# Values projected with the tokens stationary and placed by transfers

**Profiler page.** One profiled execution on the slowest core, in us unless ns is written; L12 is line 12 of the kernel. 1 busy time (PEld: TensorE's weight loads), 2 busy tenths in 40 slices (PEclk: granted clock), 3 DMA queues, 4 the chain that ended last, 5 costly groups with the idle time before them and its releaser, 6 DMA issues.

```text
span 12127.2 us, 234845 instructions
## 1 busy us (share of the span) xinstructions
PE 10076.8 (83%) x93442; PEld 7659.3 (63%) x93442; DVE 8382.0 (69%) x12233; ACT 7232.8 (60%) x12225; POOL 3142.1 (26%) x1549
## 2 busy tenths in 40 slices
PE   5888888888888888888888888888888888888887
PEld 4666666666666666666666666666666666666666
DVE  5677676676766767767667677676776766767666
ACT  4556665566655666555665556665566655666555
POOL 1222222232222322222222222232222222322223
PEclk9999999999999999999999999999999999999999
DMA  1100111001110011100111100111001110011100
GB/s 37 29 15 15 29 29 29 18 13 29 29 29 21 9 29 29 29 25 5 29 29 29 29 8 22 29 29 29 15 15 29 29 29 16 15 29 29 29 15 15
DMA packets 614470, 287.81 MB, mean 24 GB/s; under 512 B 544656, under 2 KB 547728, under 8 KB 613264
## 3 DMA queue, kind: packets, MB, share of 16 engines
q1 hardware_dynamic: 539536, 136.91, 5.6%
q10 hardware_dynamic: 73728, 134.25, 2.9%
HBM read 136.87 MB, written 134.22 MB: 22 GB/s over the span
## 4 chain that ended last, share of the span: by engine, by line
issue 34%; PE 30%; DVE 16%; ACT 10%; POOL 8%; ACTq 1%; SPq 0%; DVEq 0%; DMA 0%; POOLq 0%
PE large L692 7%; POOL pr L1395 5%; DVE qm L1242 5%; PE large L768 4%; ACT vt L912 3%; PE large L532 3%; DVE bn L1123 2%; PE large L630 2%; PE large L683 2%; PE large L696 2%; ACT pr L967 1%; PE large L553 1%; DVE g L1283 1%; DVE mx L1224 1%; PE large L543 1%
## 5 line engine op out<-in xcount | busy, mean ns | idle before, releaser
L1395 POOL TENSOR_TENSOR pr<-pr 128x1024 bf16<-128x1024 f32 x1024 | 2019.9, 1973 | 6724.1 <-ACT pr L967 6711.3
L692 PE MATMUL large<-qm,ks 128*128 128x256 f32 x8192 | 2733.8, 435 | 87.1 <-issue 87.1
L1242 DVE TENSOR_SCALAR qm<-qs,head 64x512 f32<-64x512 f32 x2048 | 1477.2, 779 | 998.2 <-PE large L696 736.7
L967 ACT ACTIVATE pr<-large 128x1024 f32<-128x1024 f32 x1024 | 1050.4, 1026 | 1503.2 <-PE large L696 1489.7
L692 PEld LDWEIGHTS large<-qm,ks 128*128 128x128 f32 x8192 | 1361.3, 209 | 140.0 <-issue 118.1
L1224 DVE TENSOR_REDUCE mx<-large 128x16 f32<-128x1024 f32 x1024 | 1206.5, 1220 | 311.7 <-PE large L630 297.8
L630 PE MATMUL large<-ks,qm 128*128 128x128 bf16 x8192 | 680.4, 241 | 886.6 <-issue 454.8
L912 ACT ACTIVATE vt<-small 64x128 bf16<-64x128 bf16 x4096 | 1117.1, 273 | 292.1 <-PE small L664 202.7
L696 PEld LDWEIGHTS large<-mt,pick 128*128 128x128 bf16 x8192 | 843.6, 103 | 682.0 <-issue 114.5
L696 PE MATMUL large<-mt,pick 128*128 128x128 bf16 x8192 | 1176.7, 227 | 0.0
L630 PEld LDWEIGHTS large<-ks,qm 128*128 128x128 bf16 x8192 | 571.3, 108 | 941.0 <-issue 845.0
(11 more groups left out here) (137 smaller groups left out, 18938.9 us busy)
## 6 DMA issues: line engine op xcount, KB each, us to landing
gfo<-x SPq DMA_DIRECT2D x512, 256.0 KB, 3.9
out<-planes ACTq DMA_DIRECT2D x512, 256.0 KB, 2.2
qm<-pos_t SPq DMA_DIRECT2D x16, 64.0 KB
ks<-c_eye SPq DMA_DIRECT2D x16, 32.0 KB
xt<-L_conv_W SPq DMA_DIRECT2D x2, 144.0 KB
dft_h<-c_dft_h SPq DMA_DIRECT2D x1, 128.0 KB
inv_h<-c_inv_h SPq DMA_DIRECT2D x1, 128.0 KB
w_p<-proj_t SPq DMA_DIRECT2D x8, 2.0 KB
```

The lines of the kernel that those rows point to most:

```text
L692: nc.tensor.matmul(o, ks[:, u % 2, 4 * s + a, :], qm[:, u % 2, 4 * s + a, :], start=True, stop=False)
L967: act(pr[:, s, :, :], slots.get("st", 2 * u + s)[:, :].rearrange("p (a n) -> p a n", a=4), ACT.Exp)\
L1242: last = v.tensor_scalar(qm[0:64, u % 2, :, h * TOK:(h + 1) * TOK], q, head[:, h:h + 1], None, ALU.mult)
L1395: eng.tensor_tensor(w.bitcast(bf16)[:, 0::2], w, w.bitcast(bf16)[:, 1::2], ALU.subtract)\
```

**Starting point.**

| | before |
|---|---|
| time, median of 3 runs | 12109.98 us (12109.95 to 12117.94) |
| span of the profiled execution | 12127.2 us |
| TensorE (PE) busy | 10076.8 us, 83% |
| VectorE (DVE) busy | 8382.0 us, 69% |
| ScalarE (ACT) busy | 7232.8 us, 60% |
| GpSimd (POOL) busy | 3142.1 us, 26% |
| mean granted TensorE clock | 0.942 of full speed |
| share of the chain of waits | issue 34%, PE 30%, DVE 16%, ACT 10%, POOL 8% |
| image loads (gfo<-x), issue to landing | 3.9 us (median), 512 transfers of 256 KB |

**Task.**

```python
xw = x1.reshape(b, hb, WIN, wb, WIN, half).transpose(0, 1, 3, 2, 4, 5)
xw = xw.reshape(b * hb * wb, WIN * WIN, half)          # windows of 8 x 8 = 64 tokens, half = 32
qkv = jnp.einsum('bnc,dc->bnd', xw, w_qkv) + b_qkv
q, k, v = jnp.split(qkv, 3, axis=-1)
q, k, v = (heads(q), heads(k), heads(v))               # 4 heads of 8 channels
q = q * hc ** (-0.5)
sim = jnp.einsum('bhic,bhjc->bhij', q, k) + pos_emb
attn = jax.nn.softmax(sim, axis=-1)
out = jnp.einsum('bhij,bhjc->bhic', attn, v)
```

**Change tried.** The values are projected the other way round: a copy of the unit's tokens, window by window, is TensorE's stationary operand, and `w_v` streams by with 64 columns, four times, so that the result has the tokens on the partitions. The copy is made by ScalarE (`window`) into the free half of a buffer, for units 0 and 1 of the next image into the weights' buffer `pr`. The eight transposes on TensorE and the eight evictions on ScalarE go. Four transfers per unit on SyncE's queue (`place_v`) carry the values from `vs` to `vt`, each with 64 partitions, whose columns are ordered anew with the ones at both ends. The sub-tile `vs` is now double buffered; its copy and its subtraction have 256 elements per partition instead of 512. The image loads stand in SyncE's program between the placements. The jobs "vt" leave the ring `small`. All other jobs keep their order.

```diff
+VW = 2 + CA
+PVS = PVW + 1
...
-        w_v = sb("w_v", [128, 128])
+        w_v = sb("w_v", [128, 2 * CA])
...
-        vs = sb("vs", [128, 2, PAIRS * TOK], bf16)
+        vs = sb("vs", [128, 2, 2, 4 * 2 * CA], bf16)
...
-        vt = sb("vt", [128, 2, 2, PAIRS, 2, PVW], bf16)
+        vt = sb("vt", [128, 2, 2, PAIRS, 2, VW], bf16)
...
+        win_units = y[:, 0, PAIRS * 2 * CA:PAIRS * 2 * CA + PAIRS * TOK]
+        win_first = [pr[:, r, 0:2, :].rearrange("p a n -> p (a n)") for r in range(2)]
...
+        def placed(sems, img, u):
+
+            return [(s.sem, s.now(img, s.per // PAIRS * (u // 2 + 1))) for s in sems]
...
+            def pixels(j, n):
+
+                if j >= 2:
+                    eng.wait_ge(pe_t1.sem, pe_t1.now(n, j - 1))
+                else:
+                    eng.wait_ge(pe_f1.sem, pe_f1.before(n, 4))
+                for s in range(2):
+                    w0 = s * HALF + 8 * j
+                    dst = piece[:, j % 2, :].rearrange("p (w s c) -> p w s c", w=8, s=2)[:, :, s, :]
+                    eng.dma_start(dst, d["x"][n, :, w0:w0 + 8, :]).then_inc(x_in[j % 2].sem, 16)
+
+            def place_v(u, img):
+
+                r = u % 2
+                eng.wait_ge(dve_v.sem, dve_v.now(img, u + 1))
+                if u >= 2:
+                    eng.sem_inc(sp_gate, 1)
+                    eng.wait_ge(pe_pv.sem, pe_pv.now(img, 2 * u - 2))
+                for b in range(2):
                     for s in range(2):
-                        w0 = s * HALF + 8 * j
-                        dst = piece[:, j % 2, :].rearrange("p (w s c) -> p w s c", w=8, s=2)[:, :, s, :]
-                        eng.dma_start(dst, d["x"][n, :, w0:w0 + 8, :]).then_inc(x_in[j % 2].sem, 16)
-
-            image(0)
-            with eng.Fori(0, B - 1) as i:
-                image(i + 1)
+                        eng.dma_start(vt[s * 64:(s + 1) * 64, r, :, :, s, 1:1 + CA]
+                                      .rearrange("p a (t b) c -> p a t b c", b=2)[:, :, :, b, :],
+                                      vs[b * 64:(b + 1) * 64, r, :, :]
+                                      .rearrange("p a (t s c) -> p a t s c", t=4, s=2)[:, :, :, s, :])\
+                           .then_inc(v_in[r].sem, 16)
+
+            def program(i, layer1, layer0, slots):
+                n = i + 1
+                if layer0:
+                    pixels(0, n)
+                    pixels(1, n)
+                if layer1:
+                    for u in range(UNITS):
+                        if u >= 1 and u + 1 < UNITS and u != MIDDLE + 1:
+                            place_v(u + 1, i)
+                        if layer0:
+                            for j in (*INPUT_AT[u], *INPUT_LATE_AT[u]):
+                                if j + 2 < 8:
+                                    pixels(j + 2, n)
+                        if u == MIDDLE:
+                            place_v(u + 2, i)
+                else:
+                    for j in range(2, 8):
+                        pixels(j, n)
+                if layer0:
+                    for u in range(2):
+                        place_v(u, n)
+
+            run(eng, program)
...
-                    nc.tensor.matmul(p[:, 512:1024], w_v[:, :], cols, start=True, stop=True).then_inc(pe_qkv.sem, 1)
+                    win = win_first[u] if nxt else win_units
+                    eng.wait_ge(act_win.sem, act_win.now(img, u + 1))
+                    for t in range(4):
+                        last = nc.tensor.matmul(p[:, 512 + 64 * t:512 + 64 * (t + 1)], win[:, 128 * t:128 * t + 128],
+                                                w_v[:, :], start=True, stop=True)
+                    last.then_inc(pe_qkv.sem, 1)
...
-                def values(u, img, nxt):
-
-                    eng.wait_ge(*slots.emptied(i, "vt", u, nxt))
-                    p = slots.get("vt", u, nxt)[:, :].bitcast(bf16)
-                    eng.wait_ge(dve_v.sem, dve_v.now(img, u + 1))
-                    for part in range(2):
-                        for t in range(4):
-                            last = nc.tensor.transpose(p[:, (4 * part + t) * 128:(4 * part + t + 1) * 128],
-                                                       vs[:, part, t * 128:(t + 1) * 128], ident_b)
-                    last.then_inc(pe_vt.sem, 1)
...
-                    eng.wait_ge(act_vt.sem, act_vt.now(i, u + 1))
+                    for wait in placed((v_in[u % 2],), i, u):
+                        eng.wait_ge(*wait)
                     eng.wait_ge(pool_rest.sem, pool_rest.now(i, 2 * u + s + 1))
                     for a in range(4):
                         for hp in range(2):
-                            o = p[:, (2 * a + hp) * PVW:(2 * a + hp + 1) * PVW]
+                            o = p[:, (2 * a + hp) * PVS + hp:][:, 0:PVW]
                             words = pr[:, s, a, hp * 128:(hp + 1) * 128].bitcast(bf16)
                             for part in (1, 0):
                                 for vpart in range(2):
-                                    last = nc.tensor.matmul(o, words[:, part::2], vt[:, u % 2, vpart, 4 * s + a, hp, :],
+                                    last = nc.tensor.matmul(o, words[:, part::2],
+                                                            vt[:, u % 2, vpart, 4 * s + a, :, 17 * hp:17 * hp + 17],
                                                             start=(part, vpart) == (1, 0), stop=(part, vpart) == (0, 1))
...
-                        if u + 2 < UNITS:
-                            values(u + 2, i, 0)
...
+                def window(u, img, nxt):
+
+                    if u >= 1:
+                        eng.wait_ge(pe_qkv.sem, pe_qkv.now(img, u - nxt))
+                    cols = g2[:, WIN * (u // 2):WIN * (u // 2 + 1), 64 * (u % 2):64 * (u % 2) + 64]
+                    win = win_first[u] if nxt else win_units
+                    act(win.rearrange("p (n w k) -> p w n k", n=PAIRS, w=WIN),
+                        cols.rearrange("p w (n k) -> p w n k", n=PAIRS), ACT.Copy).then_inc(act_win.sem, 1)
...
-                        eng.wait_ge(pe_vt.sem, pe_vt.now(img, u))
                     p = slots.get("qkv", u, nxt)
                     act(tokens(qs[:, :].rearrange("p (n t) -> p n t", n=PAIRS)), windows(p[0:64, 0:512]),
                         ACT.Identity, bias=b_q[0:64, :], scale=HC ** -0.5)
-                    act(tokens(vs[:, 0, :].rearrange("p (n t) -> p n t", n=PAIRS)),
-                        windows(p[:, 512:1024]), ACT.Copy).then_inc(act_qv.sem, 1)
+                    if u >= 2:
+                        for wait in placed((v_in[u % 2],), img, u - 2):
+                            eng.wait_ge(*wait)
+                    act(vs[:, u % 2, 0, :], p[:, 512:768], ACT.Copy).then_inc(act_qv.sem, 1)
...
-                    eng.wait_ge(pe_vt.sem, pe_vt.now(img, u + 1))
-                    if u >= 2:
-                        eng.wait_ge(pe_pv.sem, pe_pv.now(img, 2 * u - 2))
-                    p = slots.get("vt", u, nxt)[:, :].bitcast(bf16)[:, 0:1024]
-                    p = p.rearrange("p (a t s c) -> p a t s c", a=2, t=4, s=4)
-                    for part in range(2):
-                        o = vt[:, u % 2, part, :, :, :].rearrange("p (t b) k c -> p t b k c", b=2)
-                        for b in range(2):
-                            for s in range(2):
-                                last = act(o[s * 64:(s + 1) * 64, :, b, :, s * 16:(s + 1) * 16],
-                                           p[b * 64:(b + 1) * 64, part, :, s, :].rearrange("p t (k c) -> p t k c", k=2),
-                                           ACT.Copy)
-                    last.then_inc(act_vt.sem, 1)
...
+                            window(u + 2, i, 0)
                             spectrum(u // 8, 0)
                         exponentials(u, 0)
...
-                        if u == MIDDLE:
-                            values(u + 2, i, 0)
+                        if u + 3 < UNITS and u != MIDDLE:
+                            window(u + 3, i, 0)
...
+                    window(0, n, 1)
+                    window(1, n, 1)
...
-                    x = slots.get("qkv", u, nxt)[:, 512:1024].rearrange("p (w n k) -> p n w k", w=WIN, n=PAIRS)
-                    o, v1 = (vs[:, k, :].rearrange("p (n w k) -> p n w k", n=PAIRS, w=WIN) for k in (1, 0))
-                    v.tensor_tensor(o, x, v1, ALU.subtract).then_inc(dve_v.sem, 1)
+                    v.tensor_tensor(vs[:, u % 2, 1, :], slots.get("qkv", u, nxt)[:, 512:768], vs[:, u % 2, 0, :],
+                                    ALU.subtract).then_inc(dve_v.sem, 1)
...
-                    p = slots.get("pv", 2 * u + s)[:, 0:2 * 4 * PVW].rearrange("p (n c) -> p n c", n=8)
-                    then(v.reciprocal(rz[:, s, :, :], p[:, :, 32:34]))
+                    p = slots.get("pv", 2 * u + s)[:, 0:2 * 4 * PVS]
+                    sums = bass.AP(p.tensor, p.offset, [p.ap[0], [2 * PVS, 4], [PVS + 17, 2], [17, 2]])
```

(33 more changed lines are left out.)

**Outcome.** New time over old: 0.9774, so faster.

| | before | after |
|---|---|---|
| time, median | 12113.96 us (12109.95 to 12118.63) | 11844.73 us (11823.74 to 11854.26) |
| ratio | | 0.9774, 95% interval 0.976 to 0.9788 |
| span of the profiled execution | 12127.2 us | 11839.7 us |
| TensorE busy | 10076.8 us | 9811.6 us |
| TensorE idle (span less busy) | 2050.4 us | 2028.1 us |

The change made the kernel 269 us faster (2.3%). TensorE's busy time fell by 265 us and its idle time by 22 us; these are the 287 us between the two spans.

The account below looks back on a forecast made before the run. TensorE and VectorE were taken to share the limit in the sixteen attention units of an image. A little over half of TensorE's 889 us, about 470 us, was to arrive, giving 11640 us, between 11400 and 11930.

Parts of the forecast that it names:

- 470 us forecast: Whole kernel: about 470 us of TensorE's 889 us gain arrives, with the image loads' delay counted inside.
- ScalarE's copies: One copy per unit on ScalarE, busy for only 60% of the span and giving up more than it takes.
- sum of four terms: TensorE's whole gain: transposes 383.1 us, their waiting 52.0, waits before the maxima's transpose 376.7 and attended transposes 77.4; 889 us.
- a little over half: Share of TensorE's 889 us counted as arriving, about 470 us, since VectorE may still be busy when weights end earlier.
- VectorE's slack: In all 512 units together qm waited 736.7 us for TensorE's weights, 1.4 us a unit.
- halved subtraction: VectorE's subtraction of the values halves, saving at most about 176 of 352.3 us on VectorE's path.
- The transfers: Four per unit, latency hidden by more than a unit; image loads behind them may lose 50 to 100 us in all.
- slower end that was feared: Placements longer than a unit, or loads held back 15 us or more per image and section: near 12400 us; slower 0.07.
- The projection: TensorE's projection of the values stays near 1 us per unit, with four loads of 64 columns for 512 columns.

**Why the prediction was right in direction and range, and too large.**

It said faster, 11640 us between 11400 and 11930 us; the kernel takes 11844.73 us, down from 12113.96. Of the 470 us forecast 269 came.

**The main cause of the outcome.** The kernel gained what TensorE had less to compute, and almost nothing of what it had waited. By an estimate from the records of the clock, TensorE's work at full clock shrank by 308 us. Its idle time shrank by 22 us (2050 to 2028), although 506 us of waits that hung on the values' transposes and evictions went; 501 us came back in other waits, above all before the scores (886.6 to 1085.6 us). The lower clock took about 43 us more than before. These three make up the 287 us between the profiled spans.

Most of what is missing from the 470 us forecast is the price of a part that the change added, ScalarE's copies of the tokens. With the copies left out the kernel took 11702.7 us, 421 us less than the kernel before, although 447 of the 506 us of waits still came back. The loss stands at one place: the sixteen units of an image got shorter, from 289.7 to 276.5 us or 408 us in all, while the stage between the last unit of an image and the first of the next got longer, from 85.8 to 89.9 us or 128 us in all, and without the copies it took 86.2 us. Taking the transposes and evictions away with nothing in their place brought 268 us. That this equals the gain of the whole change, 269 us, does not show that the added parts were free: the change also halves VectorE's subtraction and ScalarE's first copy of the values, and pays for ScalarE's copies of the tokens.

**Two steps were mis-sized.** The first is the sum of four terms, 383.1 us of transposes and 52.0 + 376.7 + 77.4 us of waits, of which "a little over half" was to arrive. That not all would arrive was foreseen, and for a reason of the right kind: where VectorE is still busy, an earlier end of TensorE's weights buys nothing. But one share was laid over terms of two kinds. The work arrived: busy time fell by 265 us, and the 383.1 us were themselves partly recorded at the lower clock. The waits did not. A wait names only what came last, and others took its place: of the 501 us that came back 275 named VectorE, and for 129 no releaser is recorded. The second is ScalarE's copies, whose cost was put at nothing; it was 142 us. "A little over half" of 889 us had no sum behind it, so that the time fell inside a range 530 us wide says little for the size of either step.

**VectorE's slack** was judged from the 736.7 us that its instructions for spreading the queries over the heads (qm) waited for TensorE, and VectorE's own durations, but for the halved subtraction, were taken as fixed. They are not: a qm instruction took 0.47 us on average with GpSimd silent and 2.28 us with GpSimd working throughout (kernel before), the mean of all rose from 779 to 826 ns, and VectorE was 83 us busier after the change although its subtraction of the values had shrunk from 352.3 to 215.5 us. In one of the units, 10, GpSimd began before two of VectorE's instructions where it had begun after them; they went from 0.70 and 1.24 us to 1.79 and 2.85 us, and the unit from 14.9 us in 28 of 31 images to 19.7 in all. Over all their 64 executions the means of the two rose from 772 and 1318 ns to 1232 and 2020. The Trainium skill bears on this in "SBUF — State Buffer", section "Who interferes with whom": VectorE and GpSimd share one pair of ports, and an instruction of VectorE with two inputs in SBUF contends with GpSimd's reads, one with at most one input in SBUF, outside the two-port modes, does not. The trace agrees: the row maxima, read from PSUM, kept their 1.22 us, also the 128 of them in the kernel before that ran beside GpSimd for nine tenths of their time or more.

**The clock** was no term of the prediction. The granted clock fell from 0.942 to 0.929, and to 0.92 where the transposes and evictions were taken away with nothing in their place. In the one unit looked at, the fall came while TensorE stood for 2.91 us before the scores, which then took 1.87 us instead of 1.08. With VectorE's spreading of the queries cut to a quarter in both kernels, the change brought only 144 us: the clock went from 0.970 to 0.942, and the same matmuls of the weights took 2733 us instead of 2590.

**The transfers** were said to be hidden by the time of more than a unit, and they were. One of 32 KB lands in 2.9 us, the weighing of the values never shows a wait for them among its releasers, and with the transfers left out the kernel took 11890 us, not less, and its stage at the image's end 90.7 us. They held the image loads back by less than was allowed for: TensorE's wait for them rose by 32 us (16.8 to 49.2), not 50 to 100. So the slower end that was feared, a placement longer than a unit or image loads held back by 15 us or more, did not come about. "DMA: Bandwidth & Descriptors" of the Trainium skill, section "Why small descriptors are slow (HBM only)", has transfers from SBUF to SBUF free of the penalty on small pieces; in the DMA records of the changed kernel a 64-byte piece between the two tiles took 10 ns of a DMA engine on average, a 256-byte piece of the image 20 ns. Per byte the small piece took twice the time, and as no larger piece went from SBUF to SBUF, these records do not decide whether its size is what cost it.

**The projection** of the values was said to stay near 1 us a unit, and did (523.8 to 531.6 us in all). The halved subtraction was said to save at most 176 us of VectorE, and saved 137.

**ScalarE's copies** were said to be covered by its room, as it was busy for 60% of the span. In the units they were: an image's units took 276.5 us with the copies and 276.6 without. At the image's end they stand in line: TensorE waited 65.7 us for them, and the kernel without them was 142 us faster. A share of busy time over the whole span did not show this.

**What stays open.** Which engine holds the waits that returned was shown for one unit, not for all. Cutting VectorE's spreading of the queries to a quarter did not set them free: with it the change had 517 of 545 us return, the largest growths before the transposes of the attended values (63.0 to 226.2 us, for VectorE's normalisation) and before the scores. With transposes and evictions only taken away, beside the same cut of VectorE, 376 of 545 us returned and 168 us of idle time were won, so VectorE's load matters there, but is not the whole answer. What the halved subtraction brought was not tested by itself. For the 583.4 us before the scores that the profile calls "issue" no releaser is recorded. The clock could not be changed by itself, so its share is an estimate from the records.

**What to carry to other kernels.**

When an instruction is removed, count its work and the waits that named it apart: the work is a saving, a wait is one only if no other releaser comes soon after. A quick warning before building anything is how busy the other engines already are in the same stretch; here VectorE was busy for 13.20 of 14.88 us in a unit where TensorE was to get faster. When a step moves to an engine that has room on average, look for the stage where the step stands in line: here that stage cost 128 us of the 408 that the units gained. And when two engines slow each other, an earlier start of one can lengthen the other, so a saving can make single stages longer.

**What the runs showed of the hardware.**

- A TENSOR_TENSOR of VectorE with 1040 elements per partition took 1.24 us when GpSimd began a subtraction 0.4 us after it, and 2.85 us when GpSimd's product had begun before it; a TENSOR_SCALAR took 0.70 us alone and 1.79 us when GpSimd's subtraction had begun before it.
- The same unit has two lengths, 14.9 and 20.2 us, within one execution of one kernel, and in all 31 images of the kernel before the long one goes with GpSimd beginning first.
- A lower granted clock can cancel most of a saving: with VectorE's spreading of the queries cut to a quarter, the change made the work at full clock 302 us shorter and the loss to the lower clock 252 us longer, both estimates from the clock's records.
- A block of 64-byte pieces from SBUF to SBUF, 32 KB from 64 partitions, lands in 2.9 us.
